# Ordering the first half of a hybrid block by estimated engine times, with bias rows in bf16 pieces and first-half routing groups of 3, 3, 3, 3, 3, 1

### What is the reference?

```python
# layer 1: gated delta rule, 16 heads of 16 values; a scan over the 512 rows of each sequence
q, k, v = x @ Wq + bq, x @ Wk + bk, x @ Wv + bv
k = k / (norm(k) + 1e-6);  beta = sigmoid(x @ Wbeta + bbeta)
Sm = Sm + beta * outer(v - Sm @ k, k);  o = Sm @ q
x = x + o @ Wo + bo
...
# layers 2 and 4: 16 experts, 4 per row, and a shared one (256 -> 2 x 128 -> 256)
scores = sigmoid(x @ gate_w.T);  _, idx = top_k(scores + gate_b, 4)
y = y + c_e[:, None] * ((silu(g_e) * u_e) @ w2_e.T)      # for each expert e; g_e, u_e = split(x @ w13_e.T)
...
# layer 3: causal attention, 16 heads of 16, with RMS norm of q and k and RoPE
```

### What does the change do?

The main loop of the first half keeps an estimated clock for each engine. Each stage has estimated times by engine (`TAKES`); a strand carries the time at which it may go on (`at`), and in each turn the first strand in a fixed list whose time has come on TensorE's estimated clock is stepped, or else the one that comes soonest. A tile strand that is able is taken at least every 2.7 us of that clock. The preparation of a chunk, before one generator, becomes five (`normalise`, `project`, `scale`, `relate`, `fetch`), and the copy to rows, the output projection and the shared expert become strands of their own. The 16 batches of the first half are routed in six groups instead of five. The bias rows are split into three bf16 pieces on three partitions, by VectorE at the start, and added by a bf16 matmul with ones on 3 partitions; the evicted values `vv` are scaled in place in `vs`. The diff is cut.

```diff
-GROUPS = [4, 4, 4, 1, 3, 2, 4, 4, 4, 2]
+GROUPS = [3, 3, 3, 3, 3, 1, 2, 4, 4, 4, 2]
...
-HEAD_RATE, TILE_RATE, SUM_RATE, PROJECT_RATE, INVERSE_RATE = 1.4, 1.0, 0.7, 1.4, 1.1
+HOP, SLACK, EVERY = 0.25, 0.6, 2.7
+LOADS = 3.2
+TAKES = {
+    "ln_stat": [("DVE", 1.1)], "ln_rstd": [("POOL", 1.7)], "ln_norm": [("ACT", 1.2)], "ln_turn": [("PE", 0.5)],
+    "ln_out": [("ACT", 0.6)], "p_in": [("SP", 0.5), ("DMA", LOADS)],
...
+    "p_qk": [("PE", 2.1)], "p_qk_out": [("ACT", 1.0)], "p_v": [("PE", 1.2)], "p_v_out": [("ACT", 0.6)],
+    "k_sum": [("DVE", 0.45)], "k_pow": [("POOL", 7.2)], "k_scale": [("DVE", 0.9)],
+    "k_turn": [("DVE", 1.2)], "k_split": [("ACT", 1.0), ("POOL", 0.3)], "d_pairs": [("PE", 1.2)],
+    "d_keep": [("ACT", 0.4), ("DVE", 0.2)], "d_send": [("SP", 0.5), ("DMA", LOADS)],
+    "d_fetch": [("SP", 8.0), ("DMA", LOADS)], "d_row": [("DVE", 0.7)], "d_back": [("SP", 0.5), ("DMA", LOADS)],
...
+    free, moment, hop = Counter(), [0.0], [HOP]
+
     def put(*stage):
         order.append(stage)
+        if stage[0].startswith("t_"):
+            moment[0] = free["PE"]
+        for engine, us in TAKES.get(stage[0], ()):
+            begin = moment[0] if engine == "DMA" else max(free[engine], moment[0])
+            moment[0] = free[engine] = begin + us
+        moment[0] += hop[0]
+
+    done, paced = {}, [0.0]
+
+    def mark(*key):
+        done[key] = moment[0]
+
+    def ready(*key):
+        return done.get(key, free["PE"] + 1.0) <= free["PE"]
+
+    def turn_of(strands):
+
+        now = free["PE"]
+        live = [t for t in strands if not t.done]
+        able = [t for t in live if t.at <= now and (t is not solving or free["DVE"] <= now)]
+        t = able[0] if able else min(live, key=lambda t: t.at)
+        if streams[1] in able and now - paced[0] > EVERY:
+            t, paced[0] = streams[1], now
+        free["PE"] = max(now, t.at)
+        moment[0], n = t.at, len(order)
+        hop[0] = HOP if t is strands[0] else SLACK
+        t.step()
+        if len(order) == n:
+            t.at = free["PE"] + 0.2
+        elif t is streams[1]:
+            t.at = free["PE"]
+        else:
+            t.at = moment[0]
 
...
+    blocks, split = deque(), set()
+
+    def normalise():
         for n in range(NT // 2):
+            while len(blocks) > 1:
+                yield LIGHT
...
+            blocks.append((xi, xt))
+
+    def project():
+        for m in range(NT):
+            while not blocks or (m >= NR and m - NR not in chained) or m - 2 > max(split, default=m):
+                yield LIGHT
+            xi, xt = blocks[0]
+            mi, mf = yield from misc.take()
+            put("p_qk", m, xi, xt, mi, mf)
+            yield LIGHT
+            put("p_qk_out", m, mi)
+            misc.give(mi, "pke", m + 1)
+            mi, mf = yield from misc.take()
...
+                pT.give(xi, "pvm", m + 1)
+                blocks.popleft()
+            yield LIGHT
+            put("p_v_out", m, mi)
+            misc.give(mi, "pve", m + 1)
+            yield LIGHT
+            put("k_sum", m)
+            mark("square", m)
+            yield LIGHT
+
+    def scale():
+        for m in range(NT):
+            while not ready("square", m):
+                yield LIGHT
+            put("k_pow", m)
+            yield LIGHT
+            put("k_scale", m)
+            yield LIGHT
+            put("k_turn", m)
+            yield LIGHT
+            put("k_split", m)
+            split.add(m)
+            mark("split", m)
+            yield LIGHT
+
+    def relate():
+        for m in range(NT):
+            while not ready("split", m):
+                yield LIGHT
...
+    def fetch():
+        for n in range(NT // 2):
+            while not ready("sent", 2 * n + 1) or n - 2 > max(solved, default=n):
                 yield LIGHT
...
+            while not ready("inverse", m) or (m >= 24 and m // 4 - 6 not in scattered):
...
+                then = moment[0]
+                put("d_out", m, ai)
+                moment[0] = then
+                put("s_new", m)
+            else:
+                put("d_out", m, ai)
+            chained.add(m)
+            outs.append((m, ai))
+            yield LIGHT
...
+        if b < NB:
+            turned.append((b, xi, xt))
+        else:
+            yield from shared(b, xi, xt)
+
+    turned = deque()
+
+    def shares():
+        for _ in range(NB):
+            while not turned:
+                yield LIGHT
+            yield from shared(*turned.popleft())
+
+    def lift():
+        for u in range(NB):
+            yield from first_rows(u)
+            risen.add(u)
+
+    risen = set()
+
...
+                while not zeros.done:
+                    yield LIGHT
...
-    ahead, inverse, state = Strand(project()), Strand(solve()), Strand(chain())
-    while not state.done:
-        state.step()
-        streams[0].run(HEAD_RATE)
-        streams[1].run(TILE_RATE)
-        streams[2].run(SUM_RATE)
-        ahead.run(PROJECT_RATE)
-        inverse.run(INVERSE_RATE)
-        zeros.run(0.5)
-    while NB - 1 not in added:
-        advance()
+    both, solving = Strand(shares()), Strand(solve())
+    main = [Strand(chain()), Strand(rows()), Strand(relate()), Strand(scale()), Strand(project()), solving, Strand(fetch()), Strand(normalise()),
+            Strand(lift())]
+    rest = [streams[0], both, streams[2], streams[1], zeros]
+    while not all(t.done for t in main):
+        turn_of(main + rest)
+    while not both.done:
+        turn_of(rest)
...
-                o = e.matmul(psum[:, mi, 0:w], ones[:, :], bA[0:1, cols], start=False, stop=True)
+                o = e.matmul(psum[:, mi, 0:w], onesb[0:3, :], pieces[0:3, cols], start=False, stop=True)
...
-                e.matmul(psum[:, mi, 256:512], ones[:, :], boA[0:1, :], start=False, stop=True).then_inc(s["ow"], 1)
+                e.matmul(psum[:, mi, 256:512], onesb[0:3, :], pieces[0:3, 784:1040], start=False,
+                         stop=True).then_inc(s["ow"], 1)
...
+                e.tensor_copy(pieces[0:3, :], bias[0:3, :]).then_inc(s["bias"], 1)
+                dv.wait_ge(s["bias"], 1)
+                e.tensor_tensor(left, bias[0:3, :], pieces[0:3, :], ALU.subtract).then_inc(s["bias"], 1)
...
+                e.tensor_scalar(pieces[0:3, :], pieces[0:3, :], ident[0:3, 0:1], None, ALU.mult).then_inc(s["bias"], 1)
+                dv.wait_ge(s["bias"], 6)
+                for j, piece in ((1, middle), (2, low)):
+                    e.scalar_tensor_tensor(pieces[0:3, :], piece, ident[0:3, j:j + 1], pieces[0:3, :], ALU.mult,
+                                           ALU.add).then_inc(s["bias"], 1)
+                    dv.wait_ge(s["bias"], 6 + j)
...
-                e.activation(vv[m % 2], psum[:, mi, 0:256], ACT.Copy).then_inc(s["pve"], 1)
+                e.activation(vs[m % 2], psum[:, mi, 0:256], ACT.Copy).then_inc(s["pve"], 1)
...
-                                vv[m % 2].rearrange("p (h e) -> p h e", e=16), bc(f[:, 1, :], 2, 16),
+                                vs[m % 2].rearrange("p (h e) -> p h e", e=16), bc(f[:, 1, :], 2, 16),
```

More of the change, by code:

```diff
@@ L1 @@
 import math
-from collections import Counter
+from collections import Counter, deque
 import numpy as np
@@ L44 @@
 LIGHT = 0.35
-HEAD_RATE, TILE_RATE, SUM_RATE, PROJECT_RATE, INVERSE_RATE = 1.4, 1.0, 0.7, 1.4, 1.1
+HOP, SLACK, EVERY = 0.25, 0.6, 2.7
[8 more added lines that the diff above has]
+    "d_fetch": [("SP", 8.0), ("DMA", LOADS)], "d_row": [("DVE", 0.7)], "d_back": [("SP", 0.5), ("DMA", LOADS)],
+    "d_inverse": [("SP", 4.0), ("DMA", LOADS)],
+    "s_read": [("PE", 1.2)], "s_rest": [("DVE", 0.95)], "s_solve": [("PE", 1.1)], "s_took": [("ACT", 0.4)],
+    "s_add": [("PE", 1.2)], "s_new": [("DVE", 0.7)], "d_out": [("PE", 1.2)], "s_rows": [("DVE", 0.45)],
+    "o_in": [("SP", 0.5)], "o_turn": [("PE", 0.35)], "o_copy": [("ACT", 0.4)], "o_proj": [("PE", 1.1)],
+    "o_add": [("DVE", 0.45)], "g_log": [("PE", 1.9)], "g_score": [("ACT", 0.3), ("POOL", 1.0)], "g_top": [("DVE", 3.0)],
+    "g_rest": [("DVE", 1.5)], "g_pick": [("DVE", 3.0)], "g_up": [("PE", 1.8)], "g_act": [("ACT", 0.9)],
+    "g_gate": [("DVE", 0.9)], "g_down": [("PE", 1.0)], "g_res": [("DVE", 0.8)],
+    "r_count": [("PE", 2.2)], "r_tiles": [("DVE", 1.5)], "r_base": [("PE", 0.5)], "r_key": [("DVE", 1.5)],
+    "r_ends": [("DVE", 1.5)], "r_expert": [("PE", 0.5)], "r_place": [("DVE", 2.0)], "r_index": [("DVE", 1.0)],
+    "r_weight": [("DVE", 1.0)], "x_row": [("POOL", 0.7)], "x_move": [("POOL", 4.2)], "y_gather": [("POOL", 1.1)],
+    "zero": [("SP", 0.5), ("DMA", 9.0)], "y_in": [("SP", 0.5)], "y_sum": [("DVE", 0.5)], "y_store": [("SP", 0.5)],
+    "t_turn": [("PE", 0.25)], "t_up": [("PE", 0.95)], "t_down": [("PE", 0.5)], "t_in": [("SP", 0.5)],
+    "t_weight": [("SP", 0.6)], "t_out": [("SP", 0.5)], "t_turned": [("ACT", 0.4)], "t_gate": [("DVE", 0.6)],
+}
 SCATTER, SPACE = 1.3, 2
@@ L91, in __init__ @@
     def __init__(self, gen):
-        self.gen, self.done, self.result, self.credit = gen, False, None, 0.0
```

(111 more changed lines are left out.)

14 lines of the change are left out of this document (6 added, 8 removed).

### Where does the old version spend its time?

How to read it: one execution, slowest core, us unless ns; L and a number is a source line. 1 busy time by engine, 2 the same in 40 slices (tenths; PEclk the granted TensorE clock), 3 DMA queues, 4 the chain that set the end, 5 groups by cost and what they waited for, 6 DMA issues and landing times.

```text
span 6223.8 us, 150202 instructions
## 1 busy us (share of the span) xinstructions
PE 4059.0 (65%) x60135; PEld 2921.2 (47%) x60200; DVE 2513.5 (40%) x7127; ACT 2005.0 (32%) x5010; POOL 2065.1 (33%) x3065
## 2 busy tenths in 40 slices
PE   3455554466663565653667786778777878887775
PEld 2333333355442454532456553556554646555554
DVE  2322222222232322232322465656656646775333
ACT  1111110122210122210112464556545546665343
POOL 2212114411135511136420145331355152344545
PEclk7655655678775687865678897889898999999887
DMA  2221111233322333322334431233342333343655
GB/s 85 56 67 50 27 22 47 59 91 101 94 68 84 94 104 91 98 61 87 87 107 133 136 109 59 91 106 96 109 151 95 101 117 103 111 138 119 197 172 176
DMA packets 702689, 606.96 MB, mean 98 GB/s; under 512 B 337713, under 2 KB 581553, under 8 KB 701361
## 3 DMA queue, kind: packets, MB, share of 16 engines
q1 hardware_dynamic: 652848, 463.05, 26.1%
q0 software_dynamic: 49152, 134.28, 6.6%
HBM read 363.47 MB, written 233.57 MB: 96 GB/s over the span
## 4 chain that ended last, share of the span: by engine, by line
issue 30%; PE 26%; POOL 15%; DVE 12%; ACT 6%; SPq 4%; DMA 4%; another core or an unknown queue 2%; DVEq 0%; POOLq 0%; ACTq 0%
POOL region L1787 6%; PE psum L1186 4%; SPq L1902 4%; POOL xbuck L1851 3%; PE psum L942 3%; DVE region L1386 3%; PE psum L1033 2%; PE psum L1203 2%; DMA pairs<-region 1%; PE psum L1086 1%; POOL yg L1860 1%; PE psum L1178 1%; PE psum L1168 1%; PE psum L1118 1%
## 5 line engine op out<-in xcount | busy, mean ns | idle before, releaser
L1860 POOL DMA_INDIRECT yg<-ybuck,words x512 | 508.9, 994 | 680.7 <-DVE acc L1559 486.1
L1186 PE MATMUL psum<-xgT,w 128*128 128x128 f32 x4304 | 677.3, 307 | 70.1 <-DMA w<-in_w13T 23.5
L1186 PEld LDWEIGHTS psum<-xgT,w 128*128 128x128 f32 x4304 | 607.6, 216 | 118.9 <-issue 106.2
L1851 POOL DMA_INDIRECT xbuck<-srow,words x512 | 508.3, 993 | 151.8 <-issue 141.0
L942 PE MATMUL psum<-region 32*32 32x64 f32 x8192 | 257.1, 294 | 454.9 <-POOL region L1801 389.5
L919 PE MATMUL psum<-w_ident,xn 128*128 128x128 f32 x512 | 111.0, 356 | 651.9 <-ACT xn L1576 643.0
L1386 DVE TENSOR_REDUCE region<-psum 128x1 f32<-128x384 f32 (+3 forms) x704 | 417.8, 633 | 147.8 <-PE psum L1058 137.4
L1689 ACT ACTIVATE region<-psum 128x512 f32<-128x512 f32 (+3 forms) x1024 | 392.1, 453 | 207.1 <-PE psum L1075 154.9
L942 PEld LDWEIGHTS psum<-region 32*32 32x32 f32 x8192 | 214.1, 158 | 498.0 <-POOL region L1801 402.2
L1832 POOL TENSOR_SCALAR_AFFINE_SELECT region<-region 128x128 f32<-128x128 f32 x1024 | 288.8, 301 | 476.3 <-ACT region L1689 467.1
L1203 PE MATMUL psum<-w_w2T,hid 128*128 x1076 | 373.9, 432 | 88.8 <-DVE hid L1549 60.2
(11 more groups left out here) (224 smaller groups left out, 8549.2 us busy)
## 6 DMA issues: line engine op xcount, KB each, us to landing
w<-in_w13T SPq DMA_DIRECT2D x538, 256.0 KB
xg<-xbuck SPq DMA_DIRECT2D x662, 128.0 KB
ybuck<-yrow SPq DMA_DIRECT2D x662, 128.0 KB
xbuck<-x SPq DMA_DIRECT2D x40, 512.0 KB, 4.4
pairs<-region SPq DMA_DIRECT2D x64, 256.0 KB
region<-pairs SPq DMA_DIRECT2D x512, 16.0 KB, 1.8
inverse<-region SPq DMA_DIRECT2D x32, 256.0 KB, 2.6
region<-inverse SPq DMA_DIRECT2D x512, 16.0 KB, 1.9
```

What stands on the lines that cost most here:

```text
L1186: o = e.matmul(psum[:, mi, half], w13[I % 3][:, k, half], xgT[I % 2][:, k, :], start=(k == 0), stop=(k == 1), skip_group_check=True)
L1851: e.indirect_dma_start(xbuck[g % 2], bass.IndirectOffsetOnAxis(ap=posu[g % 2][:, J - ROWS0[g], k:k + 1], axis=0), srow[J % 2], None).then_ ...
L1860: e.indirect_dma_start(yg[y % 5], None, ybuck[g % 2][0:TILES_OF[g] * 128, :], bass.IndirectOffsetOnAxis(ap=posu[g % 2][:, j, k:k + 1], axi ...
```

### How fast was the old version?

| what | value |
|---|---|
| time, median of 3 runs | 6247.6 us (6241.01 to 6251.18) |
| time of the profiled execution | 6225.05 us |
| its span | 6223.8 us |
| busy: TensorE matmul, weight load | 4059.0 us (65%), 2921.2 us (47%) |
| busy: VectorE, ScalarE, GpSimd | 2513.5 us (40%), 2005.0 us (32%), 2065.1 us (33%) |
| mean granted TensorE clock | 0.781 |
| last bias matmul of the output projection starts (line 1010) | 3482.7 us |
| TensorE busy from 3300 to 6224 us, granted clock there | 2238.02 of 2924 us, 0.90 |
| expert matmuls of line 1186 up to 3250 us | 1448 of 4304, 8 to a tile |

### Did it help?

New time over old: 0.8614, so faster.

| what | before | after |
|---|---|---|
| time, median of 8 runs | 6240.56 us | 5375.42 us (5366.70 to 5382.94) |
| ratio, 95% interval | | 0.8614 (0.8599 to 0.8629) |
| time of the profiled execution, span | 6225.05, 6223.8 us | 5365.93, 5364.7 us |
| TensorE busy, matmul | 4059.0 us (65%) | 3807.0 us (71%) |
| last residual addition of layer 1 starts | 3483.2 us | 2573.4 us |

The account below looks back on a forecast made before the run. The prediction took TensorE's in-order waits, with no engine full, to bound the first 3480 us or so. It summed 6247.6 - 770 (waits) - 110 (bias) + 30 (tiles) to about 5400 us, range 5050 to 5880 us.

Parts of the forecast that it names:

- two waits: First half: TensorE's transposes wait for ScalarE's normalised rows, pair products for GpSimd's key split; 531 + 333 us up to 2700.
- the bias rows: Float32 bias matmuls, about 200 us in all; one bf16 pass instead saves about 130 us, 110 counted.
- 15 more tiles: Six groups for five in the first half add 15 tiles at about 2.0 us, costing 30 us.
- the waits' term: First half: about 70% of some 1100 us of TensorE's waits taken back, 770 us; the rest returns as other waits.
- That step: First half's list: estimated clocks list each step only when its producer should be done, with tiles filling in meanwhile.
- The tiles in the gaps: Tiles run in the first half's gaps relieve the attention but take part of the gaps; counted as nothing.
- The way to a slower kernel: Finer strands block one another where the table is off, 6 us more per chunk: about 6520 us; chance of slower 0.10.

Follow-up runs that it names:

- layer norm ahead, alone: The kernel before with only the layer norm of the projection's blocks made its own strand, up to two blocks ahead: 6067.15 us, ratio 0.9696.

### Why the time fell as far as predicted, and what in the prediction did not hold

The main cause is the order of the list, and in it one part: the preparation of a chunk (layer norm, projection, scaling of the keys, pair products, fetch) is no longer one generator that takes one chunk after another, but five that run side by side. With that part alone in the kernel before, each of the five stepped one stage a turn, the time was 5603.94 us, ratio 0.8953: 10.5 of the 13.9% by which the whole change is faster.

**What bounds the first half.** The prediction said that no engine is full and that TensorE, held by order, loses its time in two waits: for ScalarE's normalised rows and for GpSimd's key split. This held. They took 1001.5 us of the first half before; 1100 had been reckoned from the first 2700 us (of which TensorE idled 1212, read as some 1230). The Trainium skill, page "Perfetto Trace Analysis", section "Roofline", calls a kernel latency-bound where matmul and memory use are both low. As far as busy shares tell it, the trace agrees: in the first half before, matmuls were busy 1969 and weight loads 1452 of 3484 us, the DMA engines 29%, and reordering the same instructions took 616 us from it.

**How much of the waits comes back as time.** The prediction took back 70% of them, 770 us, as what is left when the rest returns as other waits. The two waits fell by 764 us. TensorE's idle time up to the last residual addition of layer 1, which marks the same point of the work in both kernels (3483.2 us before, 2573.4 after), fell by 671 us: 170 us more are put down to nothing that the profile shows, and other waits fell by some 80. So the term was some 100 us too large. Behind that addition the new kernel is 51 us slower than the old one: TensorE stands still there for 106.2 us, until a tile's rows are scattered. No term stood for that. What made up for both is TensorE's busy time ahead of the addition: it fell by 239 us, where 110 for the bias rows less 30 for 15 more tiles had been counted, 80 net. Some 110 us of it are neither bias rows nor tiles, and their cause is not shown: the granted clock was 0.75 in place of 0.69, between its levels of 1.2 and 2.4 GHz, but with the preparation's strands alone it was 0.72 and the busy time no less (1993 against 1969 us). So 5400 us stood close to 5375 partly by luck: the waits' term was 100 us too large and a loss of 51 us was missed, against some 160 us of busy time that was not counted.

**Why the stages come later.** The prediction said that the estimated clocks list each step only when its producer should be done. That step did not carry the gain. With the same strands, stepped in turn without any clock, the kernel took 5463.77 us, by the ratios 1.3% more than with the clocks, and the two waits were 159.5 us, less than the 237.0 with them. With the clocks kept but every stage at 1.3 us it took 5564.38 us. By the ratios the table gives about 70 us over stepping in turn, and the flat one was about 100 us worse than none. What moves a consumer away from its producers is the rotation: in the old generator four steps of the same chunk were listed in one turn, with nothing of another strand between them; with five strands, consecutive stages of one strand are a whole turn of other strands' work apart, and several chunks are in preparation at once.

The lists that these kernels write show which distance grew. It is not the last one: between a chunk's key split and its pair products stand 8 other stages before, 10 with the five strands alone and 5 after the change (medians of 64 chunks). Between its projection and its pair products stand 24, 172 and 59, and TensorE's wait for the key split falls roughly with this distance:

| kernel | stages from projection to pair products | TensorE's wait for the key split |
|---|---|---|
| before | 24 | 389.5 us |
| layer norm ahead, alone | 24 | 389.4 us |
| the change with a flat table | 50 | 177.0 us |
| the change | 59 | 162.6 us |
| the change without clocks | 167 | 103.3 us |
| the five strands alone | 172 | 129.9 us |

For the layer norm, the transposes stood right behind the normalisation before, 16 stages behind it with the five strands alone, and 5 after the change.

**The bias rows.** The prediction had them 130 us cheaper on TensorE and counted 110. The matmuls went from 195.3 to 65.7 us, and putting float32 back in the new order cost 105 us by the ratios. In the old order with bf16 rows and the new groups the first half was no shorter (3512 against 3484 us): it held 26 more tiles, still 997.7 us of the two waits, and 80 us more idle time that the profile puts down to nothing; what each took of the saving is not separated. The Trainium skill, page "TensorE: Matmul & The Clock Gate", section "Weight-path perf modes — Fast Weight Load (FWL) and DoubleRow", has loads of 128 weights that are not float32 at about twice the speed. The trace agrees: each of the two loads ahead of a projection's float32 bias matmul took 184 ns in the median, and the one load in bf16 90 ns.

**The groups.** The prediction charged 30 us for 15 more tiles. With the old groups in the new order the kernel took 5381.89 us, ratio 0.8599 (0.8566 to 0.8632) against 0.8614: no difference shown.

**The tiles in the gaps.** The prediction counted tiles that run in the first half's gaps as nothing. This held: up to the last residual addition 252 tiles ran against 237 before, just the 15 more that the new groups add, and 425 were left in both kernels. The attention's part, from the load of its weights on, fell from 2740 to 2616 us, but in the new order 27 tiles and a batch's gate and shared expert run between the last addition and that load, so this is in part the same work in another place. In the old order, where the load follows the addition closely, the new groups and bias rows gave 2634 us; the new order with the old groups gave 2616 us, and the preparation's strands alone 2734 us. GpSimd's busy time there (1094.7 us before, 993.3 after) was 1005.1, 1049.3 and 1092.9 us in these three, so it does not account for the difference by itself. Which wait the new groups end there was not followed up.

**The way to a slower kernel.** The prediction feared that finer strands would block one another where the table is off, up to 6520 us. With a flat table the loss was about 170 us by the ratios, and the kernel was still 11% faster than before.

### What carries over to other kernels?

Where every engine runs a fixed list in order, look at which stage each long wait of the busiest engine stands in front of, and ask how far the list puts it behind the whole path of its producers, not only the last one; cutting one serial generator into strands that take turns moved 10.5% of this kernel's time without changing an instruction. Do that before building a cost table: the table was worth about 1% on top, and a poor one lost more. In the order without the long waits, cheaper bias matmuls shortened the first half by 127 us. A wait removed by itself gave less than its length (427 us of wait for 190 us of time). And where a change moves work across the mark at which two stretches are parted, part them at an event that stands at the same point of the work: here 124 us that seem won behind one mark are 51 us lost behind the other.

### What did the runs show of the hardware?

After the change about half of TensorE's idle time in the first half, 471 of 964 us, is put down to nothing that the profile shows: 131.7 + 122.6 us in the two largest such groups alone. Between 1106 and 1126 us, in order of time (start, us, engine, line, operation, count):

```profile
1114.51 0.32 PE L1091 MATMUL psum<-region 32*32 32x16 f32 x5 [0.44 <-issue]
1115.97 0.30 PE L1091 MATMUL psum<-region 32*32 32x16 f32 x3 [1.15 <-issue]
1117.42 0.26 PE L1091 MATMUL psum<-region 32*32 32x16 f32 x3 [1.14 <-issue]
...
1126.04 1.22 PE L1091 MATMUL psum<-region 32*32 32x16 f32 x75 [0.52 <-issue]
```

One to five matmul records come every 0.7 to 1.5 us, and then 75 in 1.22 us. In the slow stretch the queues issue the 16 small fetches of a pair of chunks and GpSimd's scatters:

```profile
1106.98 9.19 SPq L2043 DMA_DIRECT2D region<-pairs  x16
```

```profile
1106.00:1126.00 20.00, 6.59 (x93) 4.14 (x83) 0.82 (x2) 0.38 (x1) 14.58 (x16) 0.50 0.46 116
```

The DMA engines are 46% busy at 116 GB/s, and the granted clock is at its lower level, 0.50. The kernel before has the same pattern (125.2 us on line 981), so the change did not bring it, but such idle time grew: 298 us in the first half before, 471 after, and about 560 without the clocks or with the flat table. Whether the small transfers hold up TensorE's instructions was not tried.
